# Tokens sorted on the chip by their rarest expert pair, five pairs dense and the rest in four sorted segments

## The edit

The experts are ordered by how many tokens use them (a rank from pairwise comparisons of counts), and taken in pairs in that order. The first five pairs (`PA`) are run for all tokens, in segments of 1024 (two blocks): the shared expert and two pairs (`NA1`) in a first pass of 24 blocks, three pairs (`NA2`) in a second of 24. A token's level is the rarest pair that it uses beyond those five, 0 if none. During the first pass the tokens' rows (normalised features, number, and coefficients by rank) are scattered to DRAM in the order of falling level, by 32 indirect DMAs. Between the passes come four sorted segments of 1024 tokens. Each is loaded, its rows and coefficients are turned by TensorE, the coefficients go through DRAM to be broadcast, and it runs pairs two at a time (a double, four blocks) up to the highest level in it, at least one double. Its sums are turned back and scattered to the tokens' own places in DRAM; in the second pass they are loaded, turned and added. GpSimd's product is now silu(gate) times coefficient, ahead of the product with up, which is done in place in PSUM; VectorE takes it over in 10 blocks of the first pass and in the first 8 blocks of the second.

The diff, cut to its core (the names of buffers and semaphores are left out):

```diff
+NA1 = 2
+NA2 = 3
+PA = NA1 + NA2
+LV = NPAIR - PA + 1
+NS = 4
+U1 = 2 + 2 * NA1
+N1 = NS * U1
...
+    SEG = 2 * BLK
+        def segments(eng):
+            packed = eng.value_load(depths[0:1, 0:1], min_val=0, max_val=32 ** NS - 1)
+            doubles = [eng.snap(packed // 32 ** s % 32 // 2 + 1, min_val=1, max_val=16) for s in range(NS)]
+            first = [N1]
+            for s in range(NS):
+                first.append(eng.snap(doubles[s] * 4 + first[s], min_val=N1 + 4, max_val=N1 + 4 * 16 * (s + 1)))
+            return first, doubles
...
         @block.sync
+            rank_by_tile = rank_dram[0:NE].rearrange("r (s i a p) -> r s i a p", s=NS, a=2, p=P)
+            def load_segment(s):
+                if s >= 2:
+                    sp.wait_ge(ids_ready, s - 1)
+                rows = rows_dram[s * SEG:(s + 1) * SEG].rearrange("(p t) e -> p t e", t=ST)
+                sp.dma_start(xr_coef[s % 2].rearrange("p (t e) -> p t e", e=NE), rows[:, :, X_COEF:XW]
+                             ).then_inc(xr_in[s % 2], 16)
+                sp.dma_start(xr[s % 2], rows[:, :, 0:X_COEF]).then_inc(xr_in[s % 2], 16)
+            def store_coefs(s):
+                sp.wait_ge(coef_s_ready, s + 1)
+                for a in range(2):
+                    sp.dma_start(rank_by_tile[:, s, :, a, :],
+                                 coef_s[a * NE:(a + 1) * NE, :].rearrange("r (i p) -> r i p", p=P)).then_inc(coef_s_out, 16)
+            sp.wait_ge(rows_out, 16 * NT)
+            load_segment(0)
+            load_segment(1)
...
         @block.tensor
+            def gate_up(n, w, moving, at, q):
+                if not (isinstance(n, int) and n == 0):
+                    pe.wait_ge(silu_ready, n)
+                (wh, wl), (mh, ml) = w, moving
+                for what, to in ((0, g_bank), (1, u_bank(q))):
+                    mine = slice(what * D, (what + 1) * D)
+                    mm3(to, (wh[:, mine], wl[:, mine]), (mh[:, at], ml[:, at])).then_inc(gu_ready, 1)
...
+            pe.wait_ge(depth_ready, 1)
+            first, doubles = segments(pe)
+            turn_segment_coefs(0)
+            turn_segment(0, 0)
+            turn_segment(0, 1)
+            def double(n, s, before, extra, begins=None):
+                moving = (xs_h[s % 2], xs_l[s % 2])
+                at = [slice(b * BLK, (b + 1) * BLK) for b in range(2)]
+                if begins is not None:
+                    pe.wait_ge(xs_ready, 2 * s + 1)
+                pe.wait_ge(gu_l_ready, n - (N1 - 2))
+                gate_up(n, GU[0], moving, at[0], 0)
+                down(n - 3, before[0], 1, 1)
+                extra(0)
...
+                gate_up(n + 3, GU[1], moving, at[1], 3)
+                pe.wait_ge(wd_l_ready, n - (N1 - 2))
+                down(n, WD[0], 0, 0, begins)
+            def segment(s):
+                def extra(u):
+                    if u == 0 and s + 1 < NS:
+                        turn_segment_coefs(s + 1)
+                    elif u in (1, 2) and s + 1 < NS:
+                        turn_segment(s + 1, u - 1)
+                    elif u == 3 and s > 0:
+                        turn_sorted_sums(s - 1, 0)
+                double(first[s], s, RING if s > 0 else (A[0][1], A[1][1], A[1][1]), extra, NS + s)
+                later_doubles(pe, first[s], doubles[s], lambda n: later(n, s))
+                if s > 0:
+                    turn_sorted_sums(s - 1, 1)
...
         @block.vector
+            def first_pass(n):
+                s, m = divmod(n, U1)
+                by = weigher(n)
...
+                    weigh_here(n, m % 2, cb_a[a % 3])
+                times_up(n, m % 2, n % 4, sg[m % 2] if by is None else sgc[m % 2])
+                if n >= 1:
+                    low(n - 1, (n - 1) % 4)
...
+            for s in range(NS):
+                last = dve.tensor_scalar(over[0:1, s * n_g:s * n_g + LV - 1], misc[0:1, 33:32 + LV], s * SEG + 0.5, None,
+                                         ALU.is_gt, ALU.add, accum_out=depth[0:1, s:s + 1])
...
         @block.gpsimd
+            for n in range(2, U1):
+                first_pass(n)
+            low_a(2, 2)
+            pool.wait_ge(pos_ready, 1)
+            for j in range(NT):
+                pool.indirect_dma_start(rows_dram, bass.IndirectOffsetOnAxis(pos[:, j:j + 1], 0), xc[:, j, :], None)\
+                    .then_inc(rows_out, 16)
+            for n in range(N1 - 2, N1):
+                first_pass(n)
+            pool.wait_ge(depth_ready, 1)
+            first, doubles = segments(pool)
+            def scatter(s, t):
+                b = t // TB
+                if t % TB == 0:
+                    pool.wait_ge(yr_ready[b], s + 1)
+                col = s * ST + t
+                pool.indirect_dma_start(moe_dram, bass.IndirectOffsetOnAxis(ids[:, col:col + 1], 0), tile(yr, t), None)\
+                    .then_inc(yr_out[b], 16)
...
```

More of the change, by code:

```diff
@@ L37 @@
 C_WB = 384
-C_TRI = 512
 C_IOTA = 576
@@ L292, in later_pairs, with xn_tile @@
[L292 to L306, removed]
+        def xn_tile(j):
+            return xc[:, j, 0:D]
@@ new lines, in columns, with block_columns, weigher, weighed @@
+        def columns(s, b):
+            return slice(s * SEG + b * BLK, s * SEG + (b + 1) * BLK)
+        def block_columns(k):
+            return slice(k * BLK, (k + 1) * BLK)
+        def weigher(n):
+            s, m = divmod(n, U1)
+            if m < 2:
+                return None
+            return "pool" if s == 0 or (s == NS - 1 and m >= U1 - 2) else "dve"
+        def weighed(n):
+            return sum(weigher(i) == "pool" for i in range(n + 1))
+        BEHIND = N1 - weighed(N1 - 1)
@@ new lines, in recurrent_block_kernel @@
+        LAST_DVE = 8
+        N2 = NS * 2 * NA2
+        turns = [("coef", 0), ("x", 0, 0), ("x", 0, 1)]
+        for s in range(NS):
+            if s + 1 < NS:
+                turns += [("coef", s + 1), ("x", s + 1, 0), ("x", s + 1, 1)]
+            if s > 0:
+                turns += [("y", s - 1, 0), ("y", s - 1, 1)]
+        turns += [("y", NS - 1, 0), ("y", NS - 1, 1)]
+        for k in range(0, NB, 2):
+            turns += [("add", k), ("add", k + 1), ("back", k), ("back", k + 1)]
+        turn = {what: i for i, what in enumerate(turns)}
@@ L309, in _, with later_doubles @@
+        def later_doubles(eng, first, doubles, body):
+            with eng.Fori(1, 17, 4) as begin:
+                with eng.If(begin < doubles):
+                    with eng.Fori(begin, begin + 4) as i:
+                        with eng.If(i < doubles):
+                            body(eng.snap(i * 4 + first, min_val=N1 + 4, max_val=N1 + 4 * 80))
         @block.sync
@@ L352, in store_results @@
[L352 to L387, removed]
@@ new lines, in _ @@
+            chosen = [experts(0)]
+            load_a_weights(0, chosen[0])
+            for c in range(NCH):
+                sp.wait_ge(coeft_out[c], 32)
+            load_a_coefs(0, chosen[0], 0)
+            chosen.append(experts(1))
+            load_a_weights(1, chosen[1])
+            load_a_coefs(1, chosen[1], 0)
+            chosen.append(experts(2))
+            load_a_coefs(2, chosen[0], 1)
+            sp.wait_ge(wa_l_ready, 1)
+            load_a_weights(2, chosen[2])
+            chosen.append(experts(3))
@@ new lines, in _, with later_a_coefs @@
+            sp.wait_ge(wa_l_ready, 2)
+            load_a_weights(3, chosen[3])
+            begin = experts(PA)
+            load_gate_up(begin, 0)
+            second = experts(PA + 1)
+            load_gate_up(second, 1)
+            def later_a_coefs(a):
+                s, i = divmod(a, NA1)
+                before, j = divmod(a - 3, NA1)
+                sp.wait_ge(h_ready, before * U1 + 2 * j + 4)
+                load_a_coefs(a, chosen[i], s)
+            later_a_coefs(3)
+            chosen.append(experts(4))
@@ new lines, in store_coefs @@
+            def store_coefs(s):
[6 more added lines that the diff above has]
+            load_segment(1)
+            sp.wait_ge(depth_ready, 1)
+            first, doubles = segments(sp)
+            store_coefs(0)
@@ new lines, in _, with load_second_pass, use, use_down @@
+            sp.wait_ge(zero_rows_out, 16)
+            def load_second_pass(a, done):
+                s, i = divmod(a - NS * NA1, NA2)
+                done()
+                load_a_coefs(a, chosen[NA1 + i], s)
+            def segment(s):
+                n0 = first[s]
+                def use(j):
+                    if s > 0 or j >= 2:
+                        sp.wait_ge(sgc_ready, n0 + (2 * j - BEHIND - 2))
+                    load_s_coefs(s, j)
+                def use_down(j, chosen):
+                    if s > 0 or j >= 2:
+                        sp.wait_ge(wd_l_ready, n0 + (2 * j - N1 - 2))
+                    load_down(chosen, j % 2)
+                def gate_up(j, chosen):
+                    if s > 0 or j >= 2:
+                        sp.wait_ge(gu_l_ready, n0 + (2 * j - N1 - 2))
+                    load_gate_up(chosen, j % 2)
```

(255 more changed lines are left out.)

878 lines of the change are left out of this document (529 added, 349 removed).

## The computation

```python
def _route(x, router_w, e_bias):
    scores = sigmoid(x @ router_w.T)                       # [T, 64]
    sfc = scores + e_bias                                  # bias: 0.8 * normal noise per expert
    group_scores = top_k(sfc.reshape(T, 8, 8), 2)[0].sum(-1)
    smask = the 8 experts of each of the 4 best groups
    topk_idx = top_k(where(smask > 0, sfc, 0), 8)[1]
    w = take_along_axis(scores, topk_idx, 1)
    return topk_idx, 2.5 * w / (w.sum(-1) + 1e-20)
...
coef = zeros((T, 64)).at[arange(T)[:, None], topk_idx].add(topk_w)
g = einsum('th,ehi->tei', x, Wg)                           # 64 experts, 128 -> 64
u = einsum('th,ehi->tei', x, Wu)
h = silu(g) * u * coef[:, :, None]
moe_out = einsum('tei,eih->th', h, Wd)
shared = silu(x @ SWg) * (x @ SWu) @ SWd                   # 128 -> 128 -> 128
...
xn = layernorm(x); s = attn(xn); out = x + s * silu(moe_out + shared)
```

## The kernel as it stood

| | |
|---|---|
| median of 3 runs | 437.41 us (436.55 to 439.58) |
| the profiled execution | 438.35 us, span 436.5 us |
| TensorE busy | 374.6 us (86%), 1573 matmuls |
| VectorE busy | 332.6 us (76%) |
| ScalarE busy | 230.8 us (53%) |
| GpSimd busy | 246.2 us (56%) |
| mean granted TensorE clock | 0.953 of full speed |
| DMA | 51.20 MB |

### One profiled run, no edit

How to read it: one execution, slowest core, us unless ns; L and a number is a source line. 1 busy time by engine, 2 the same in 40 slices (tenths; PEclk the granted TensorE clock), 3 DMA queues, 4 the chain that set the end, 5 groups by cost and what they waited for, 6 DMA issues and landing times.

```text
span 436.5 us, 7121 instructions
## 1 busy us (share of the span) xinstructions
PE 374.6 (86%) x1573; PEld 294.5 (67%) x1574; DVE 332.6 (76%) x701; ACT 230.8 (53%) x426; POOL 246.2 (56%) x193
## 2 busy tenths in 40 slices
PE   0788477589999999999999998999999999999994
PEld 0687464457777777777767776777677776777772
DVE  6999999557777777677676779676777767777677
ACT  1683627154555565555555563555555555555562
POOL 1345382035665766666656655567566675665761
PEclk9995569698999999999999998999999999999999
DMA  8000002228555665556655563766655666556662
GB/s 267 9 0 2 1 0 50 47 62 169 118 126 139 155 149 114 125 133 152 152 123 123 129 149 75 212 163 140 139 123 125 150 146 143 120 124 152 141 148 96
DMA packets 36611, 51.20 MB, mean 117 GB/s; under 512 B 22896, under 2 KB 29680, under 8 KB 31984
## 3 DMA queue, kind: packets, MB, share of 16 engines
q1 hardware_dynamic: 36592, 50.99, 50.1%
HBM read 47.83 MB, written 3.15 MB: 117 GB/s over the span
## 4 chain that ended last, share of the span: by engine, by line
DVE 31%; PE 31%; POOL 14%; issue 14%; ACT 5%; DMA 2%; SPq 1%; DVEq 1%; ACTq 0%; POOLq 0%
POOL ht L1190 14%; PE gu_ps L398 9%; PE gu_ps L400 7%; PE gu_ps L399 7%; DVE mt L1013 6%; ACT hh_all L770 5%; DVE w_l L994 5%; DVE hl_all L1000 2%; PE y_ps L399 2%; PE y_ps L400 2%; PE y_ps L398 2%; DMA cb<-coef_by_expert 2%; DVE taken L958 1%; DVE bn L844 1%; DVE xn L1027 1%
## 5 line engine op out<-in xcount | busy, mean ns | idle before, releaser
L1190 POOL TENSOR_TENSOR ht<-mt,cb 128x512 f32<-128x512 f32 x136 | 201.4, 1485 | 113.4 <-DVE mt L1013 111.3
L1000 DVE TENSOR_TENSOR hl_all<-ht,hh_all 128x512 fp32r<-128x512 f32 x144 | 136.5, 948 | 47.8 <-ACT hh_all L770 47.8
L770 ACT ACTIVATE hh_all<-ht 128x512 fp32r<-128x512 f32 x144 | 90.6, 629 | 75.4 <-POOL ht L1190 75.4
L398 PE MATMUL gu_ps<-xh,w_l 128*128 128x512 f32 x272 | 112.0, 412 | 21.3 <-DVE w_l L994 21.3
L1013 DVE TENSOR_TENSOR mt<-gu_ps,sg 128x512 f32<-128x512 f32 x144 | 98.6, 685 | 40.7 <-PE gu_ps L400 40.5
L775 ACT ACTIVATE sg<-gu_ps 128x512 f32<-128x512 f32 x144 | 85.6, 594 | 73.3 <-PE gu_ps L400 69.2
L400 PE MATMUL gu_ps<-xh,w_h 128*128 128x512 f32 x272 | 108.1, 397 | 0.0
L399 PE MATMUL gu_ps<-xl,w_h 128*128 128x512 f32 x272 | 107.7, 396 | 0.0
L398 PEld LDWEIGHTS gu_ps<-xh,w_l 128*128 128x128 f32 x272 | 51.6, 190 | 46.3 <-issue 31.3
L400 PEld LDWEIGHTS gu_ps<-xh,w_h 128*128 128x128 f32 x272 | 51.7, 190 | 12.4
L399 PEld LDWEIGHTS gu_ps<-xl,w_h 128*128 128x128 f32 x272 | 51.8, 191 | 10.8
(11 more groups left out here) (188 smaller groups left out, 368.6 us busy)
## 6 DMA issues: line engine op xcount, KB each, us to landing
cb<-coef_by_expert SPq DMA_DIRECT2D x72, 512.0 KB, 5.7
raw<-in_wgu SPq DMA_DIRECT2D x72, 64.0 KB, 2.2
raw<-in_wd SPq DMA_DIRECT2D x72, 32.0 KB, 2.1
x_sb<-in_x SPq DMA_DIRECT2D x8, 256.0 KB, 4.6
out_y<-xn SPq DMA_DIRECT2D x8, 256.0 KB, 4.3
coef_by_expert<-sfc SPq DMA_DIRECT2D x8, 128.0 KB, 2.5
cst<-in_const SPq DMA_DIRECT2D x1, 360.0 KB, 6.2
wle_sb<-in_wle_pad SPq DMA_DIRECT2D x1, 256.0 KB, 4.8
```

The source lines that it names most:

```text
L398: pe.matmul(out_ap, ll, rh, start=start, stop=False, skip_group_check=True)
L770: act.activation(hh[b], ht[b % 2][:, :], ACT.Copy).then_inc(s["hh_ready"], 1)
L1000: dve.tensor_tensor(hl[b], ht[b % 2][:, :], hh[b].bitcast(F32), ALU.subtract)\
L1190: pool.tensor_tensor(ht[b % 2][:, :], mt[b % 2][:, :], by, ALU.mult).then_inc(s["h_ready"], 1)
```

## A guess before measuring

Bound by its expert loop, 2.29 us a block, TensorE busy 140.34 of 150.00 us. 437 - 119 (52 fewer blocks) + 62 (added work) = 380, put at 375 us as transposes should partly fill gaps; range 347 to 403 us.

## Timing with the edit

The kernel now needs 24.7% more time.

The changed kernel takes 545.51 us (median of 4 runs, 543.7 to 549.29) against 437.88 us: a ratio of 1.247, with a 95% interval of 1.239 to 1.255. It is 108 us slower, though it does what the prediction counted on: 92 blocks instead of 144, 44 of them in 11 doubles.

What follows compares the result with a forecast made beforehand.

Steps and rivals of the forecast that it cites:

- 5.7 us for such a load: Between first pass and first segment: coefficients written and broadcast, one such load taking 5.7 us, within a bubble of some 15 us.
- The strongest way to the other side: Sorted segments reach nearly all levels (6, 5, 5, 4 doubles, 128 blocks): 37 us saved against 62 added, 462 us.
- the guess of 11 doubles: Sorted segments: six doubles in the first, then 2, 2 and 1 guessed; 44 blocks, so 92 remain in all.
- bubble before the first segment: Between first pass and first segment: 32 row scatters, load back, transposes, coefficients written and broadcast; some 15 us.
- loop starts later: Before the expert loop: ranking the coefficients and a longer sort, 7 us.
- 24 blocks of the first pass: First dense pass: 2.29 us a block plus 0.1 us of growing dynamic waits, 57 us.
- 44 sorted blocks, steady: Sorted segments' 11 doubles: 2.29 us a block plus 0.1 us of growing dynamic waits, 105 us.
- turning at the segments: At the sorted segments: 20 transposes more per segment on the same path, at eight in 1.97 us; 20 us.
- second pass and end: After the segments: 57 us of blocks, 8 for 32 transposes of returning sums, 3 of longer tail, 17 as before.
- dynamic waits: In the blocks that remain: dynamic waits grow by 0.1 us on each of 92 blocks, 9 us.

## Looking back

### Why the prediction was wrong

**The measured outcome: one load ran on few of the DMA engines.** The kernel became 108 us slower, 545.5 against 437.9 us, because the coefficients of a sorted pair are loaded by one transfer whose outermost dimension is 2 (2 rows, 64 copies, 1024 elements). It takes 19 us for 512 KB with the next such load in flight beside it, and the 16 DMA engines are then busy for 18% of the time (2.9 engines' worth, all transfers together). Loading the same bytes of the same rows at the same point as two transfers of 64 copies x 1024 brought the load to 4.0 us and the kernel to 416.1 us: 129 us by this one statement. With the copies written as 4 x 16, a double (two pairs on two blocks of 512) took 11.9 us; with 64 as outermost dimension it took 8.7 us, and with 2 it took 21.7 us. Two transfers that kept the 2 gained nothing (556.2 us). And the kernel before, with its 64 copies written as 2 x 32 and nothing else done to its loads, went from 438.6 to 875.2 us.

The Trainium skill, "DMA: Bandwidth & Descriptors", section "Why a DMA increments its semaphore by 16 and not by 1", says that a transfer runs on the largest number of engines up to 16 that divides the slowest dimension (other than 1) of both access patterns, and that such a transfer from this kind of queue takes the lowest-numbered ones. The traces fit both halves: 21.7, 11.9 and 8.7 us a double for 2, 4 and 64, the last no longer set by the loads, and no gain from two transfers in flight. How many engines one transfer used, and which, was not read here.

**The step that failed.** The prediction put the load of a sorted pair's coefficients at "5.7 us for such a load", the landing time of the loads of the kernel before, and counted it once, ahead of the first segment. It took the bytes and the source as what makes two loads alike, and not their shape. The load took 19 us in place of 5.7 us; it occurs 22 times, and each is longer than the work that it should hide behind: two pairs need 8.7 us of TensorE, and their loads 21.7 us.

**The chance.** A chance of 0.93 for faster rested on the sum of work. The strongest way to the other side was seen in the tokens' depth, had the sorted segments needed all levels (462 us). That was the wrong risk: the guess of 11 doubles was met exactly, 44 sorted blocks, by some luck (6, 3, 1 and 1 doubles, where 6, 2, 2 and 1 were guessed). A load that waits behind nothing and takes 19 us was not considered.

**What was right, and what was mis-sized,** can be read from the kernel with the load mended, which is the kernel that the prediction had in mind. It was predicted at 375 us with a range to 403 us, and takes 416 us (ratio to before 0.952, 0.944 to 0.960): the direction was right for it, the size not. The range was also narrower than its reasons: it was said to cover up to 14 doubles and a bubble before the first segment of up to 30 us, but three doubles more (29 us) and 15 us more of bubble on 375 us make 419 us, not 403. The terms, from its trace:

| term | predicted | measured |
|---|---|---|
| loop starts later | 7 us | 4.4 us (94.1 against 89.7) |
| 24 blocks of the first pass | 57 us (2.39 each) | 64 us (2.67 each) |
| 44 sorted blocks, steady | 105 us (2.39 each) | 96 us (2.18 each) |
| bubble before the first segment | 15 us | 26 us (35 less a double of 8.7) |
| turning at the segments | 20 us (80 transposes) | 52 us, later three segments and the step to the second pass (95.5 less five doubles of 8.7) |
| second pass and end | 85 us (57, 8 for 32 transposes, 3, and 17 as before) | 80 us |

The 17 us are what the kernel before has left of its span: 436.5 - 89.7 - 144 x 2.29. With the loop's start at 89.7 us before the change, the left column gives 379 us and the right one 412 us, the span of that kernel.

The sorted blocks are cheaper than feared: dynamic waits cost nothing that can be seen, and TensorE is busy 98% of the steady stretch. The first pass cost 7 us more than its term and the bubble 11 us more. In the first pass GpSimd is busy from 116 to 158 us with the 32 row scatters, which the sum had only in the bubble behind it; that they are the 7 us was not tested.

What was underrated most is the change of segment. It was costed as TensorE's transposes alone, 20 us, and took 52 us over its doubles. By the matmuls' times in the trace (marks at 236.5, 264.1, 285.4, 308.3, 324.1 and 332 us), the first doubles of the second, third and fourth segments took 19, 14 and 7 us more than a steady double, the other two doubles of the second segment 4 us more, and the step from the last double to the second pass 8 us. In a change the transposes of rows, coefficients and sums, the coefficients' way through DRAM and the loads from one issuing queue follow on each other; TensorE's clock falls (0.80 in that stretch, 0.66 in the bubble), and two of the four segments run only one double to hide it. Which of these sets the 52 us was not separated. Moving 1.5 MB of dense loads out of the way of the second segment's weights shortened one wait of TensorE (8.71 to 2.73 us) and changed the total by nothing that can be told (414.6 against 416.1 us): the sorted coefficients now came behind the same bytes and landed 6.54 us after their issue, and TensorE waited 8.78 us a little later. What the least cost of a change would be stays open.

### What to carry to other kernels

Cost a transfer by its shape as well as by its bytes: look at the outermost dimension of both access patterns, and when two rows are to be broadcast, write one transfer per row, so that the copies stand outermost. A low DMA share while an engine waits for DMA is the mark of it (0.18 at 64 GB/s here, 0.61 at 156 GB/s with the load mended). And where work is cut into stages by data, count what each change of stage brings in series, 7 to 19 us here, beside the work that it adds.

### What the runs showed of the hardware that was not expected

- A load of this shape also holds up transfers behind it. In the changed kernel the 32 KB weight loads landed after 8.8 us instead of 2.1 us, and in the kernel before, with nothing changed but its coefficient loads, after 6.8 us instead of 2.1 us. The 64 KB weight loads of the two kernels hardly show it (2.5 and 2.6 us against 2.2 us); why was not tested. In the changed kernel the instruction that issues a 32 KB load took up to 4.65 us (median 0.57 us). In the kernel with two half transfers of outermost dimension 2, that issue is 19% of the chain of waits.
- Waiting makes the work that is left slower: in the changed kernel's sorted part the granted clock was 0.75 and about half of the matmuls took 0.63 us, with the load mended 1.00 and 0.40 us.
- VectorE's low part (128x512) takes 681 ns on the mean in the changed kernel, where it reads one operand from PSUM. In the kernel before, where both came from SBUF, its median was 682 ns, but single ones took up to 1654 ns and the mean was 948 ns; with that kernel slowed by its loads the mean was 768 ns. What it competed with was not tested.
- The 32 indirect scatters cost GpSimd 0.96 to 1.47 us each, mostly 1.27 us from one to the next; in the mended kernel they stand in the chain of waits until 157.18 us, right up to the end of the first pass.
